# GNN layer with an expert FFN: each node tile's transform is placed one edge group later in TensorE's order

**Profiler page.** One profiled execution on the slowest core, in us unless ns is written; L12 is line 12 of the kernel. 1 busy time (PEld: TensorE's weight loads), 2 busy tenths in 40 slices (PEclk: granted clock), 3 DMA queues, 4 the chain that ended last, 5 costly groups with the idle time before them and its releaser, 6 DMA issues.

```text
span 831.8 us, 14503 instructions
## 1 busy us (share of the span) xinstructions
PE 740.3 (89%) x4571; PEld 679.4 (82%) x4571; DVE 525.4 (63%) x1186; ACT 437.5 (53%) x916; POOL 540.1 (65%) x535
## 2 busy tenths in 40 slices
PE   1258979998998999899899999989999599999992
PEld 1247969997997999799799989979997499999992
DVE  6486656665665666666566566656642558777872
ACT  5346665555556555655555655565550374544450
POOL 5587777777777677777777777777710146656552
PEclk9999999999999999999999999999999799999996
DMA  8933333333333333333333333333305100000000
GB/s 265 328 115 92 100 101 97 97 99 102 96 96 96 96 96 89 89 97 94 100 96 97 91 95 96 96 89 96 97 26 203 52 2 18 21 25 25 18 20 29
DMA packets 38623, 75.64 MB, mean 91 GB/s; under 512 B 7918, under 2 KB 22782, under 8 KB 38554
## 3 DMA queue, kind: packets, MB, share of 16 engines
q0 software_dynamic: 19968, 54.55, 22.7%
q1 hardware_dynamic: 18074, 19.41, 7.2%
q10 hardware_dynamic: 512, 0.85, 0.4%
HBM read 68.30 MB, written 6.48 MB: 90 GB/s over the span
## 4 chain that ended last, share of the span: by engine, by line
PE 67%; DVE 7%; issue 7%; ACT 6%; POOL 4%; ACTq 3%; DMA 3%; DVEq 1%; SPq 0%; POOLq 0%
PE ps L1185 33%; PE ps L1168 17%; PE ps L1129 5%; PE ps L1131 5%; PE ps L1130 5%; POOL gath L426 3%; DVE lo L832 3%; DMA gath<-xn_d,idx_col 2%; ACTq L584 2%; ACT hi L573 1%; ACTq L579 1%; ACT ring L586 1%; ACT xn L551 1%; DVE ps L842 1%; DMA src_rows<-in_src_dram 1%
## 5 line engine op out<-in xcount | busy, mean ns | idle before, releaser
L426 POOL DMA_INDIRECT gath<-xn_d,idx_col x416 | 435.3, 1046 | 151.4 <-issue 126.6
L1185 PE MATMUL ps<-w,ring 128*128 128x256 f32 (+1 forms) x1600 | 377.7, 387 | 14.2 <-ACT ring L586 14.2
L1185 PEld LDWEIGHTS ps<-w,ring 128*128 128x128 f32 (+1 forms) x1600 | 297.5, 191 | 57.1 <-ACT ring L586 16.2
L832 DVE SCALAR_TENSOR_TENSOR lo<-gath,norm_col,hi 128x256 fp32r<-128x256 f32 x416 | 185.0, 481 | 134.1 <-ACT hi L573 134.1
L1168 PE MATMUL ps<-sel,hi 128*128 128x272 f32 x832 | 197.9, 320 | 33.6 <-DVE lo L832 33.4
L586 ACT ACTIVATE ring<-ps 128x896 f32 (+1 forms) x139 | 129.8, 934 | 185.1 <-DVE ps L842 184.7
L573 ACT ACTIVATE hi<-gath,norm_col 128x256 fp32r<-128x256 f32 x416 | 181.2, 502 | 17.8 <-DMA gath<-xn_d,idx_col 17.8
L1168 PEld LDWEIGHTS ps<-sel,hi 128*128 128x128 f32 x832 | 139.4, 193 | 44.3 <-issue 37.7
L1168 PE MATMUL ps<-sel,lo 128*128 128x272 f32 x832 | 175.1, 292 | 0.0
L826 DVE TENSOR_TENSOR sel<-iota,key_win 128x816 fp32r<-128x816 f32 (+1 forms) x139 | 139.0, 1000 | 0.0
L1168 PEld LDWEIGHTS ps<-sel,lo 128*128 128x128 f32 x832 | 133.0, 192 | 0.0
(11 more groups left out here) (154 smaller groups left out, 564.9 us busy)
## 6 DMA issues: line engine op xcount, KB each, us to landing
gath<-xn_d,idx_col POOLq DMA_INDIRECT x416, 2.8
w<-in_L_gnn_weight_dram SPq DMA_DIRECT2D x16, 256.0 KB, 5.9
w_all<-in_L_ffn_W_dram SPq DMA_DIRECT2D x8, 512.0 KB, 7.8
out_dram<-o SPq DMA_DIRECT2D x12, 256.0 KB, 2.2
x<-in_x_dram SPq DMA_DIRECT2D x2, 640.0 KB, 7.9
xn_d<-xn SPq DMA_DIRECT2D x2, 640.0 KB, 3.3
w_raw<-in_L_ffn_W_dram SPq DMA_DIRECT2D x2, 512.0 KB, 4.1
x<-in_x_dram SPq DMA_DIRECT2D x1, 768.0 KB, 8.2
```

The source lines that it names most:

```text
L426: nc.gpsimd.indirect_dma_start(out=gath[:, slot, :], out_offset=None, in_=xn_d, in_offset=bass.IndirectOffsetOnAxis(ap=idx_flat[:, j:j + 1 ...
L832: V.scalar_tensor_tensor(out=lo[:, j % (2 * GT), :], in0=gath[:, j % (4 * GT), :], scalar=norm_flat[:, j:j + 1], in1=hi[:, j % (2 * GT), : ...
L1185: done = mm(bank[4 + t % 2][0:n, 0:D], agg[:, h, r, col:col + n], w[:, r, h, :], start=k == 0, stop=k == UNITS - 1)
```

**Old kernel.**

| | before |
|---|---|
| median of 3 runs | 830.08 us (830.01 to 832.11) |
| the profiled execution | 833.62 us, its span 831.8 us |
| PE busy | 740.3 us (89%) |
| POOL busy | 540.1 us (65%) |
| DVE busy | 525.4 us (63%) |
| ACT busy | 437.5 us (53%) |
| gathers, L426 on POOL, x416 | 435.3 us busy, 126.6 us of issue gaps before them, 17.0 us waiting for `lo` |
| transform, L1185 on PE, x1600 | 377.7 us busy, 14.2 us idle before, released by the copy into the ring |
| chain that ended last | PE 67%, of it L1185 33% and L1168 17% |

**Task.**

```python
# x: 3125 nodes x 256; 53125 edges sorted by dst; 16 relations
def _L0_gnn_ref(h, weight, norm, src, dst, rel_type):
    transformed = jnp.einsum('ni,rio->rno', h, weight)      # weight: 16 x 256 x 256
    msg = transformed[rel_type, src] * norm
    return jax.ops.segment_sum(msg, dst, num_segments=h.shape[0])

x = x + _L0_gnn_ref(_layernorm(x, axis=-1), L0_gnn_weight, edge_weight1, src, dst, edge_type_16)
# then a routed FFN: 8 experts, the top 2 of the whole input, d_ff 512, gelu, a residual, a layer norm
x = x + _L0_ffn_ref(_layernorm(x, axis=-1)[None], Wr, br, W1, b1, W2, b2, gamma, beta)[0]
```

**Modification.** A tile's units may begin only in a group later than `GROUPS_FOR[t]`, not in that group itself.

```diff
@@ def plan():
         start = at
-        while at < NT * UNITS and at - start < PER_GROUP and GROUPS_FOR[at // UNITS] <= g:
+        while at < NT * UNITS and at - start < PER_GROUP and GROUPS_FOR[at // UNITS] < g:
             at += 1
         out.append((start, at))
```

**Estimate beforehand.** TensorE was taken to bound the middle of the kernel. About 10 us of idle time at the wraps, 6 us of clock and 0.8 us from the first tile made together about 15 us: 815 us, range 810 to 823.

**Effect.** The kernel now needs 1.1% less time.

| | before | after |
|---|---|---|
| median | 830.29 us (830.01 to 832.11, 4 runs) | 822.2 us (820.97 to 824.05, 4 runs) |
| ratio | | 0.989 (0.9875 to 0.9906) |
| the profiled execution | 833.62 us, span 831.8 | 820.97 us, span 819.2 |
| first product of the router (end of the GNN part) | 654.50 us | 640.76 us |

The changed kernel is 8.1 us faster by the medians. The kernel before was measured again beside the experiments, with medians of 832.24 and 832.73 us; against those the gain would be 10 us.

The account below looks back on a forecast made before the run.

Parts of the forecast that it names:

- Where the time is lost before: Between 90 and 610 us: TensorE idles 13.6 us for the ring copy and 5.0 us for `lo`, at the ring's wraps.
- What the change does: At the wraps: six units stand before the group's sums where two stood, two after, none needing the newest copy.
- How small the moved wait is: At the wraps: idle time falls from 4.8 to 3.1 us at the first, from 1.9 to 0.5 at six others.
- the forecast's sum: Idle time saved at the wraps: 1.7 us at the first plus 6 x 1.4 us at the others, 10 us.
- GpSimd as the limit: Gathers and issue gaps fill 562 us, with 17.0 us of waiting for `lo`; they bind beyond about 16 us gained.
- The clock: Six 50 us stretches lose about 1.5 us each to a lower clock; most dips going brings back 6 us.
- The way to the other side: The wait returns whole before the next sums, the clock dips as before, six units (2.5 us) add: about 832 us.

Follow-up runs that it names:

- the filler: The kernel before, with seven products into an unused PSUM bank put ahead of the wait for the copy at seven wraps: 835.03 us, ratio 1.0024.
- one copy at the wraps: The first of the two copies at the ring's wraps left out: 813.1 us from the kernel before, 814.39 us from the changed kernel.

**Why the prediction was right in its direction and nearly twice too large.**

The forecast was 815 us, 15 us below before, with a range to 823. It was 822.2.

The kernel became faster because TensorE no longer waits for the second copy at the ring's wraps (13.6 us before, none after) and because most of the low clock behind these waits went with them. It became less fast than forecast because some 8 us of waiting came back in front of other sums, and because the gathers on GpSimd then set the pace. In the profiled executions the gain up to the router is 13.7 us, close to the forecast, but partly by luck: too little idle time went (5.5 us, where 10 was put down), and the clock gave more (about 10 us, where 6 was put down). Of what is left, 1.1 us was lost behind the router, and 4.6 us lie between the profiled executions and the medians. Those are in no term and within the spread of the kernel before over its 24 runs (829.9 to 835.4 us); what they are is open.

**Where the time is lost before.** Right. The kernel before lost its time at the wraps of the ring, every third node tile. There ScalarE copies each window twice, four groups in a row; the path of copy, `hi`, `lo` and carry takes 4.7 us per group where TensorE needs 4.1 (4.69 us from one first copy to the next, 109.95 to 114.64 us; 4.10 us for six units and the sums behind them, 184.64 to 188.74 us), and TensorE waits 1.9 us for the last copy just as the tile that needs it begins.

**What the change does.** Right. By starting each tile one group later, the group ahead of the wrap's last copy has six units where it had two, and no transform waits for a copy any more (13.6 us between 90 and 610 us before, none after). The wait comes back smaller in front of the next sums, because `hi` stands behind the copy on ScalarE.

**How small the moved wait is.** Wrong, the largest of the terms that were missed. The forecast had 3.1 us at the first wrap and 0.5 us at the six others, 6 us in all; it was 4.9 us at the first (1.98 + 0.33 + 2.55), and 1.32, 1.64, 1.62, 1.95, 0.83 and 0.85 at the others, 13.1 us. Instead of 18.6 - 6 = 12 us of idle time (the forecast's sum said 10) only 5.5 us went. Two things were left out:

- *ScalarE's copies of the transposed rows into `acc`.* They are placed by when a tile is done, so the change moved them a group later too, from ahead of a wrap's last copy to right behind it, in front of the `hi` that TensorE now waits for. That is 0.5 us per wrap: with these copies one group later still, and fewer gathers, the waits fell from 8.2 to 4.6 us and the time from 809.0 to 805.4 us.
- *The gathers.* Without a third of them the changed kernel's waits at the wraps fell from 13.1 to 8.2 us, the GNN part became 6.2 us shorter (640.76 to 634.58 us), and the time fell from 822.2 to 809.0 us, with some 5 us of that behind the GNN part, where no gather runs.

Together the two cover the miss: with both taken away 4.6 us of waiting were left, less than the 6 of the forecast.

**GpSimd as the limit.** The forecast said that gathers would bind only beyond a gain of about 16 us, from 17.0 us of waiting in the whole run. That step failed: by the traces the gathers held back 3.5 us at a gain of 13.7. The limit is one of rate, to be read per period: one wrap to the next is 17 groups, 51 gathers. Before, at 435.3 us of work and 126.6 us of gaps for 416, they take 1.35 us each, 68.9 us per period, where the kernel took 71.9 (359.39 / 5). After, at 445.6 and 120.6 us, they take 1.36 us each, 69.4 us per period, and the kernel took 69.7 (348.34 / 5). So the changed kernel runs close to the rate of its gathers: from the second wrap to the seventh GpSimd waited 12.2 us for `lo` before and 3.7 us after, and ScalarE now waits 22.8 us for gathers. GpSimd's waits in that stretch, before and after:

```profile
POOL gath L426 <- DVE lo L832: 12.2, 13, 1.2
```

```profile
POOL gath L426 <- DVE lo L832: 3.7, 12, 0.3
```

In the long stretches between wraps this idles TensorE little, as all its waits from 180 us on are at wraps. That it costs there because ScalarE and VectorE arrive without the lead that covers the slow groups is the likely reading, not a shown one. In the last two wraps, where the chain no longer runs through the gathers, the wait is 0.83 and 0.85 us, the same as with fewer gathers (0.82 and 0.87).

What the gathers hold back stands in a square of four medians, with one edit of difference in each direction:

| | before | with the change | gain |
|---|---|---|---|
| all gathers | 830.3 (832.2 beside the row below) | 822.2 | 8.1 (10.0) |
| a third of the gathers left out | 826.4 | 809.0 | 17.4 |

The change takes the wait for the copy and most of the low clock at the ring's wraps away, which is worth about 17 us; the gathers on GpSimd hold part of that, 7 to 9 us by the medians and 3.5 to 3.9 us by the traces (up to the router's product, and from the second wrap to the seventh). The gap between the two is open; the profiled run of the changed kernel was the fastest of its four. Before the change the gathers held little: leaving a third out took 2.8 us off ahead of the second wrap and nothing off the stretch from there to the seventh (359.39 and 359.47 us).

**The clock.** The forecast had 1.5 us for each of six stretches at low clock, and most of them gone, 6 us together. Direction right, price somewhat low: it came to about 10 us, and the transform's matmuls took 367.2 us after for 377.7 before, with the same work. The granted clock was 0.97 in six of ten stretches of 50 us before and in one after. With the waits for the copy filled by useless products, and the order of all else as before, five of the six went too, and each had cost about 2.0 us. The Trainium skill, "TensorE: Matmul & The Clock Gate", section "HAM oscillation — how this bites in real kernels", describes the same pattern: waits between stretches of matmuls let the clock fall, and the next stretch starts slow. The trace agrees in kind: 4.51 us for six units behind a wait of 1.89 us, 2.75 us when the wait is filled or 1.32 us long. The waits in the Trainium skill's example are 3 to 5 us; here 1.9 us were enough in six of seven cases. The length of the wait alone doesn't decide it, as the fourth wrap before shows, with a wait of 1.92 us and a mean clock of 1.00 in its stretch of 50 us.

**The sum.** From the second wrap to the seventh the changed kernel is 11.05 us shorter. Idle time gives 4.6 us of it (11.5 to 6.9), three stretches of low clock fewer about 6. The first wrap gave no idle time back (4.8 us before, 4.9 after), as gathers already bound ahead of it: with a third of them left out the changed kernel's waits there were 2.6 us.

**The way to the other side.** The forecast's rival, in which the whole wait and the low clock come back in front of the next sums and six units are added at the end (832 us), did not come about: the wait came back at 0.8 to 1.95 us where 1.9 had been, and only one stretch of low clock stayed.

**What to carry to other kernels.**

When a wait is moved rather than removed, walk the engine that releases it: everything that stands there between the old and the new releaser, small copies too, goes into the new wait. And before adding up gains, divide each other engine's work by the period of the pattern, not by the run: an engine with 17 us of slack in 830 had 3.0 us in 71.9 per period, and most of that went when the rest sped up. Where TensorE idles for some 2 us at a time, look at the granted clock of the stretch, since the idle time may cost as much again.

**What the runs showed of the hardware.**

- A wait of 1.9 us on TensorE was followed in six of seven cases by a spell at the lower of its two clock levels (1.2 instead of 2.4 GHz) that cost about 2.0 us, as much as the wait itself. With a third of the gathers left out and no change it was five of seven, with waits of 1.89 to 1.95 us. In the changed kernel it happened behind one of seven wraps, the one with the wait of 1.95 us, and not behind the first with 2.55 us; in the kernel with the filler it did happen behind such a wait of 2.55 us. So the length of the wait does not decide it.
- A gather's mean time differs from kernel to kernel at a nearly constant median (947 to 957 ns), so it is the slow ones that are more or longer: 1046 ns before, 1071 ns after, 1070 ns with the filler, 1058 and 1060 ns with one copy at the wraps, 1089 to 1132 ns with a third left out. It does not follow the kernel's speed, as the kernels with one copy are the faster ones. What slows them is open.
- A gather occupies GpSimd for 0.95 us (median) and lands 2.8 us after its issue. The Trainium skill, "Perfetto Trace Analysis", section "DMA Instruction — SWDGE (GPSIMD)", says that the profiled length of such an instruction is the making of its descriptors and not the transfer; the trace agrees in so far as the instruction ends long before its data have landed. It is this time on GpSimd, at 1.36 us a piece in the mean with its gap, that sets the rate here, while the DMA engines are busy 0.34 of the time.
- Seven more products at each of seven wraps went with a gap of 3.91 us before the router's product where 1.05 us had been, and no wait named. Two packets on the instruction queues fall into it; whether they are its cause was not tried.
